# A chain of graph layers: PE's window registers in fours, GpSimd's weighing held, place rows a step ahead, PE's placings moved

## The edit

In `te` PE takes its window registers by `Fours`: eight in a step, two loads of four, before `flat` and before `ends`. `Fours.load` now also serves PE's start at step -1. GpSimd's weighing of step t waits for VectorE's second weighing of step t, where it waited for ScalarE's weights of step t. In all four passes the load of the place rows of step t + 1 is issued in step t. In `a2e` PE's eight placings of a step (two after `ends`, two after `columns`, four at the end) now stand two before `sums` 0, two after `sums` 1, two after `ends`, two after `columns`.

```diff
--- before.py
+++ after.py
@@ -1141,8 +1141,8 @@
 
     def load(self, t0):
 
-        if t0 == 0:
-            self.now, self.then = self.fetch(self.first) + self.fetch(self.first + 4), []
+        if t0 <= 0:
+            self.now, self.then = self.fetch(t0 * 8 + self.first) + self.fetch(t0 * 8 + self.first + 4), []
 
     def ahead(self, t, half):
 
@@ -1269,11 +1269,18 @@
             def _(sp):
                 n_early = early(sp, s_early) if early is not None else 0
 
+                def fetch_places(t):
+                    b = t % 2
+                    if t > 1:
+                        apart(sp, s_turned, t * 2 - 2 if dot else t - 1, s_passed_sp)
+                    sp.dma_start(place_row[b][:, :], tables.place[bass.ds(t * 8, 8), :].rearrange("k e -> (k e)").rearrange("(a n) -> a n", a=1).to_broadcast([P, 8 * P])).then_inc(s_place[b], 16)
+
                 def fetch(t, j):
                     b = j % 2
-                    if not isinstance(t, int) or t > 1:
-                        apart(sp, s_turned, t * 2 - 2 if dot else t - 1, s_passed_sp)
-                    sp.dma_start(place_row[b][:, :], tables.place[bass.ds(t * 8, 8), :].rearrange("k e -> (k e)").rearrange("(a n) -> a n", a=1).to_broadcast([P, 8 * P])).then_inc(s_place[b], 16)
+                    if t == 0:
+                        fetch_places(0)
+                    if lives(t + 1):
+                        fetch_places(t + 1)
                     if guarded and lives(t):
                         if not isinstance(t, int) or t > 1:
                             apart(sp, s_peak, t - 1, s_passed_sp)
@@ -1307,7 +1314,7 @@
                 def weigh_by_pool(t):
                     if lives(t):
                         r, ks = t % RING, slice(4, 6)
-                        apart(pool, s_weight, t + 1, s_passed)
+                        apart(pool, s_summand, t * BY_DVE + 2, s_passed)
                         apart(pool, s_rows[r * 4 + 2], t // RING * 32 + 32, s_passed)
                         pool.tensor_tensor(by_head(r, ks), by_head(r, ks), head_weights(r, ks), ALU.mult).then_inc(s_pooled, 1)
 
@@ -1333,7 +1340,7 @@
 
             @block.tensor
             def _(pe):
-                windows = None if kind == "neg" and node is None else Windows(nc, order, mybir.EngineType.PE, 4 if dot else 8, U)
+                windows = None if kind == "neg" and node is None else (Fours if dot else Windows)(nc, order, mybir.EngineType.PE, 4 if dot else 8, U)
 
                 def of_node(t, j):
                     if not lives(t):
@@ -1421,8 +1428,10 @@
                         sums(t - 1, n, 1)
                         query(t + 1, n, 0, 8)
                         query(t + 1, n, 1, 10)
+                        windows.ahead(t + 1, 0)
                         flat(t, b)
                         sums(t - 1, n, 2)
+                        windows.ahead(t + 1, 1)
                         ends(t, b)
                         sums(t - 1, n, 3)
                         sums(t - 1, n, 4)
@@ -1430,14 +1439,21 @@
                         sums(t - 1, n, 5)
                         sums(t - 1, n, 6)
                         back(t, b)
+                        windows.turn_over()
                     elif beside is not None:
                         u = t - LAG
                         now, late = 0 <= u < NB, 0 <= u - 1 < NB
                         of_node(t + 1, j + 1)
                         if now:
                             r.starts(pe, u, range(0, 4))
+                        if late:
+                            r.put(pe, u - 1, 0)
+                            r.put(pe, u - 1, 1)
                         sums(t - 1, n, 0)
                         sums(t - 1, n, 1)
+                        if late:
+                            r.put(pe, u - 1, 2)
+                            r.put(pe, u - 1, 3)
                         flat(t, b)
                         if now:
                             r.starts(pe, u, range(4, 8))
@@ -1446,20 +1462,17 @@
                         sums(t - 1, n, 3)
                         ends(t, b)
                         if late:
-                            r.put(pe, u - 1, 0)
-                            r.put(pe, u - 1, 1)
+                            r.put(pe, u - 1, 4)
+                            r.put(pe, u - 1, 5)
                         sums(t - 1, n, 4)
                         sums(t - 1, n, 5)
                         columns(t, b)
                         if late:
-                            r.put(pe, u - 1, 2)
-                            r.put(pe, u - 1, 3)
+                            r.put(pe, u - 1, 6)
+                            r.put(pe, u - 1, 7)
                         back(t, b)
                         sums(t - 1, n, 6)
                         sums(t - 1, n, 7)
-                        if late:
-                            for k in range(4, 8):
-                                r.put(pe, u - 1, k)
                     elif gat:
                         of_node(t + 1, j + 1)
                         sums(t - 1, n, 0)
```

## The program it belongs to

```python
edge_index = jnp.stack([src, dst])
x = _layernorm(x + _L0_gnn_ref(x, edge_index, ...))   # two GAT layers (4 heads x 64, then 1 x 64), softmax over dst, self loops
x = _layernorm(x + _L1_gnn_ref(x, ..., edge_index, 6250))   # two heads of 128, exp(-leaky_relu), sums over src
x = _layernorm(x + _L2_gnn_ref(x, src, dst, ...))   # attention by dot products, 8 heads x 32, softmax over src
x = _layernorm(x + _L3_gnn_ref(x, edge_index, ...))   # two GCN layers with batch norm

# L2, the layer of the pass "te":
s = jnp.einsum('ehd,ehd->eh', q[row], k[col])
m = jax.ops.segment_max(s, row, num_segments=n)
p = jnp.exp(s - m[row])
denom = jax.ops.segment_sum(p, row, num_segments=n)
attn = p / denom[row]
out = jax.ops.segment_sum(attn[:, :, None] * v[col], row, num_segments=n)
```

## Where the time went without the edit

| | before |
|---|---|
| median of three runs | 10577.43 us |
| profiled execution, its time | 10562.02 us |
| its span | 10560.2 us |
| busy: PE, VectorE, ScalarE, GpSimd | 57%, 55%, 43%, 56% |
| mean granted TensorE clock | 0.697 |

### One profiled run, no edit

One profiled execution on the slowest core, in us unless ns is written; L12 is line 12 of the kernel. 1 busy time (PEld: TensorE's weight loads), 2 busy tenths in 40 slices (PEclk: granted clock), 3 DMA queues, 4 the chain that ended last, 5 costly groups with the idle time before them and its releaser, 6 DMA issues. The chain is left out here.

```text
span 10560.2 us, 139064 instructions
## 1 busy us (share of the span) xinstructions
PE 6052.1 (57%) x32642; PEld 4164.1 (39%) x32642; DVE 5842.9 (55%) x17509; ACT 4585.2 (43%) x14026; POOL 5896.9 (56%) x6034
## 2 busy tenths in 40 slices
PE   5775666666466556555555577888873333333335
PEld 3443344444333333333333344555553222333335
DVE  8997566666455555554555567888882121211113
ACT  6985322222344444433323226777753333322333
POOL 7986455554444444424666615666655666466663
PEclk8998766666566666667676788888886555555557
DMA  1332333332222222223433325666641111111111
GB/s 54 116 103 91 98 99 99 99 100 75 61 63 65 78 63 63 65 63 92 110 108 108 106 84 167 177 175 177 176 132 45 47 47 46 39 24 23 24 24 35
DMA packets 518718, 903.15 MB, mean 86 GB/s; under 512 B 149411, under 2 KB 258877, under 8 KB 517564
## 3 DMA queue, kind: packets, MB, share of 16 engines
q0 software_dynamic: 226304, 550.69, 19.8%
q1 hardware_dynamic: 291644, 343.69, 10.6%
HBM read 820.41 MB, written 73.07 MB: 85 GB/s over the span
## 5 line engine op out<-in xcount | busy, mean ns | idle before, releaser
L1324 POOL DMA_INDIRECT all_Y<-table,all_row x3328 | 3219.2, 967 | 2795.3 <-DVE all_Y L1600 1440.1
L1898 POOL DMA_INDIRECT all_Y<-table,all_row x1664 | 1574.0, 946 | 814.7 <-issue 487.4
L1377 PE MATMUL be_ps_u<-all_Y,be_onehot 128*128 128x258 f32 x1664 | 652.9, 531 | 522.9 <-DVE all_acc L1612 281.3
L1914 PE MATMUL g2e_ps_u<-all_Y,g2e_onehot 128*128 128x64 f32 x1664 | 389.4, 387 | 804.1 <-issue 769.4
L1377 PE MATMUL a1e_ps_u<-all_Y,a1e_onehot 128*128 128x264 f32 x1664 | 799.8, 617 | 80.3 <-DVE all_acc L1612 79.4
L1914 PE MATMUL g1e_ps_u<-all_Y,g1e_onehot 128*128 128x128 f32 x1664 | 367.9, 353 | 828.1 <-issue 739.5
L1942 DVE TENSOR_TENSOR all_acc<-all_acc,g1e_ps_u 128x128 f32 x832 | 238.8, 287 | 966.9 <-DMA all_window<-kept_window_dst 772.3
L1942 DVE TENSOR_TENSOR all_acc<-all_acc,g2e_ps_u 128x64 f32 x832 | 183.6, 221 | 1018.8 <-DMA table<-g2l_tile 860.4
L1914 PEld LDWEIGHTS g2e_ps_u<-all_Y,g2e_onehot 128*128 128x128 f32 x1664 | 386.9, 321 | 806.6 <-issue 794.1
L1612 DVE TENSOR_TENSOR all_acc<-all_acc,be_ps_u 128x258 f32 x832 | 350.5, 421 | 599.0 <-DMA all_Y<-table,all_row 404.9
L1377 PEld LDWEIGHTS be_ps_u<-all_Y,be_onehot 128*128 128x128 f32 x1664 | 373.0, 254 | 754.7 <-issue 646.7
(11 more groups left out here) (557 smaller groups left out, 16298.0 us busy)
## 6 DMA issues: line engine op xcount, KB each, us to landing
all_Y<-table,all_row POOLq DMA_INDIRECT x4992
a1e_place_row<-places_dst SPq DMA_DIRECT2D x104, 256.0 KB
a2e_place_row<-places_dst SPq DMA_DIRECT2D x104, 256.0 KB
be_place_row<-places_src SPq DMA_DIRECT2D x104, 256.0 KB
te_place_row<-places_src SPq DMA_DIRECT2D x104, 256.0 KB
all_Y<-lows_dst SPq DMA_DIRECT2D x98, 256.0 KB
all_Y<-codes_dst SPq DMA_DIRECT2D x98, 256.0 KB
all_acc<-lows_src SPq DMA_DIRECT2D x98, 256.0 KB
```

Of the source, the lines that this page charges most:

```text
L1324: pool.indirect_dma_start(out=rows[:, r, k, :], out_offset=None, in_=table, in_offset=bass.IndirectOffsetOnAxis(ap=order.row[:, t * 8 + k: ...
L1377: pe.matmul(ps_u[k % 4][:, 0:R], onehot[b][:, k, :], rows[:, t % RING, k, WEIGHT0:value_c0 + HC] if dot else summand[:, b, k, :], start=Tr ...
L1898: pool.indirect_dma_start(out=rows[:, r, k, :], out_offset=None, in_=table, in_offset=bass.IndirectOffsetOnAxis(ap=order.row[:, t * 8 + k: ...
L1914: last = pe.matmul(ps_u[u][:, k * width:(k + 1) * width], onehot[b][:, k, :], rows[:, r, k, :], start=True, stop=True)
```

## A guess before measuring

The prediction took VectorE to bound the third pass (1240.38 of 1390 us busy), with both engines often idle in the second. 35 + 10 + 5 = 50, less a few us of new waits, gave 45 us: 10532 us, range 10485 to 10580.

## On the chip

About level: a run takes 0.36% more time than it did.

The kernel got slower: 10623.13 us against 10593.94 us before, medians of 11 runs each, ratio 1.0036, 95% interval 1.0025 to 1.0046. (The two medians are 29 us apart, 0.28%; the ratio on record is estimated from the runs and comes to 38 us.) The three runs that the prediction started from had a median of 10577.43 us. The profiled execution of the changed kernel took 10636.44 us (span 10634.6 us, mean granted TensorE clock 0.687); the profiled executions lie 74 us apart, the medians 29 us: the profiled execution of the kernel before, 10562.02 us, was faster than each of its 11 timed runs, so the passes read from it may be somewhat short.

What follows compares the result with a forecast made beforehand.

Steps and rivals of the forecast that it cites:

- PE's registers in fours: Third attention pass, in front of PE's query products: loads in fours lie before waits PE has anyway; 35 us back.
- GpSimd's weighing held: Third pass: 42 us lost in VectorE's weighings comes back, about 50 us if the backward scan stands aside; counted 10 us gained.
- waits behind the scan: Prediction's sum only allowed for new waits in general: a few us, taken off 50 us to give 45 us.
- The way to the other side: Backward scan blocked 0.7 us in all 104 steps (+73 us), outweighing 42 us of weighing; then about 10595 us.
- Second pass, PE's placings moved: Second pass, between transpose back and end columns: same four placings before and after, only reordered; nothing to 5 us gained.
- Place rows a step ahead: Loads of the place rows: they arrive in time in the trace; issuing them a step earlier brings 0 to 5 us.

## Review

### Why the prediction was wrong

The prediction was 10532 us, 45 us or 0.4% below the 10577.43 us that it started from. Over 11 runs each the kernel went from 10593.94 to 10623.13 us: 29 us slower by the medians, 0.36% (38 us) by the ratio on record. The main cause is the part that holds GpSimd's weighing back until VectorE's second weighing is over: alone it made the kernel 76 us slower.

- **PE's registers in fours: 35 us gained. Right.** With this part alone the kernel was 45 us faster (ratio 0.9957), the third pass 33 us shorter, and VectorE's wait in front of the products fell from 47.6 to 13.8 us.
- **GpSimd's weighing held: 10 us gained. Wrong, and this is the step that failed.** Alone it made the kernel 76 us slower (ratio 1.0078) and the third pass 90 us longer, and it is the main cause of the outcome. The prediction set two terms against each other: 42 us that VectorE's weighings lose beside GpSimd's come back, and VectorE's backward scan may lose 50 us instead. That is a loss of 8 us if the scan is held up; the 10 us of gain stood only as a middle between that and the case in which it is not. The first term came true (894 to 687 ns a weighing, 41 us). The scan, with two SBUF operands like the weighing, was held up in every step but one: 411 to 1150 ns in the whole change, 76 us. GpSimd's weighing ended at 7104.73 and the scan at 7105.01, and that distance of 0.28 us came back step after step. The Trainium skill, SBUF — State Buffer, section "SBUF: two separate sides", calls this an exclusive lock of the port pair that VectorE and GpSimd share, taken by a VectorE operation with two SBUF inputs (against a GpSimd operation that reads SBUF) or by the GpSimd operation, whichever starts first. On the block the trace agrees, and with GpSimd held until VectorE's fade was over the scan was at 413 ns again, though that kernel was slower still (10684.25 us, third pass 1541 us) for waits in front of the forward scan that the runs do not explain. On the order it agrees only in part: in 10 of 93 overlaps before the change VectorE's weighing had started first by the records, by up to 0.45 us, and still ended behind GpSimd's.
- **What was missed: the hold also lengthened waits behind the scan, which the prediction put at a few us.** A delayed weighing delays sums that have time. A delayed backward scan has PE waiting: it stood idle for 1.3 us in front of the end columns instead of 0.6 (means over 56 and 58 steps). In a step read closely its granted clock was 0.50 where it was 1.00 before the change, the columns took 0.61 us instead of 0.40, and four sums 2.13 instead of 1.16; the columns were that slow in 37 of 56 steps against 8 of 58. VectorE waited for the columns and the transpose behind them: 104 us in the pass instead of 36. These 67 us are about as much as the scan's own delay. With four unused transposes put into PE's idle time the clock was 0.93 instead of 0.79, that wait 35 us and the pass 1444 us instead of 1483, which supports that the clock carried the wait. How much of the 39 us is the clock's is not shown: the scan became 29 us shorter too, other waits grew by 50 us, and that kernel ran on another chip than the changed one. The Trainium skill, TensorE: Matmul & The Clock Gate, section "What's actually happening", says that the clock is throttled to half by default and that activity releases it; the levels 0.50 and 1.00 of this trace agree.
- **The way to the other side.** The prediction's own strongest objection was that the scan is held up for 0.7 us in every step, which makes a kernel of 10595 us, 18 us above its 10577.43. It had the mechanism and the size of the block (73 us against 76 measured), but not the price of the waits behind it. The kernel came out 29 us slower by the medians, 38 us by the ratio.
- **Second pass, PE's placings moved: 0 to 5 us gained. Too small.** The moved placings alone made the kernel 24 us faster (ratio 0.9982, 0.9973 to 0.9992). The prediction counted the placings between two synchronising points, found as many before as after and called it even. The wait in front of the forward scan fell from 221 to 131 us and the one in front of the row scan rose from 409 to 506 us, so the two together did not fall, and where the gain lies is not shown; unchanged passes vary by 15 us between profiles.
- **Place rows a step ahead: 0 to 5 us gained. Not contradicted.** Alone they brought 13 us, ratio 0.9988, with an interval that reaches 1.0000.
- The parts alone add up to +5 us by their ratios, the whole to +38 us. The difference is at the edge of the noise of the five ratios, or an interplay that no run here tells apart.

### What to carry to other kernels

When a wait is moved away from one operation, ask which operation it now falls on and who waits for that one; 0.7 us on an operation with slack and 0.7 us on one that stops PE are not the same price. When PE gets a new idle gap in a step, read the granted clock in the stretches behind it before and after, since what follows can run at half clock, as it did here. And look for all operations of one kind, here those with two SBUF operands, before a GpSimd operation is placed beside one of them: GpSimd's 1.28 us met the weighing, then the backward scan, then, held past the fade, the backward row scan (599 ns instead of 439), and that last kernel was the slowest of the three (10684.25 us).

### What the runs showed of the hardware

- A VectorE operation with two SBUF operands that overlapped GpSimd's multiplication of SBUF operands ended 0.28 us (scan) or 0.56 us (weighing of 512 values) behind it, however early it started: 0.98 and 1.26 us for a scan of 0.41 us, and 2.28 us for a weighing of 0.68 us whose record starts 0.44 us ahead of GpSimd's. GpSimd's own time stayed at 1.27 us; in one step, in which the scan's record starts 0.01 us ahead, the scan kept its 0.41 us and GpSimd took 1.46 us. Operations with one operand in PSUM beside it kept their time: adds 0.40 us, forward scan 0.42 us.
- With four extra transposes a step on PE its granted clock in the pass was 0.93 instead of 0.79, and the mean of the sums' matmuls 440 ns instead of 513 (461 before the change).
